# The last of eight loop passes written out behind the loop, without the preparation of a ninth

**Profile.** The page is one execution under the profiler, slowest core; times in us unless marked ns, Lnnn a source line. Parts: engine busy times, 40 slices in busy tenths (PEclk is TensorE's granted clock), DMA queues, the critical chain, the costliest instruction groups (busy, mean ns, idle before and its releaser), DMA issues. The chain is left out here.

```text
span 2123.4 us, 30587 instructions
## 1 busy us (share of the span) xinstructions
PE 1891.6 (89%) x9064; PEld 1468.1 (69%) x9064; DVE 1829.1 (86%) x1967; ACT 1235.3 (58%) x1807; POOL 1321.6 (62%) x590
## 2 busy tenths in 40 slices
PE   6599829999999999999999999999999999999900
PEld 3233227888788788878787878787887788778800
DVE  6556649989998989898988998899888988998869
ACT  3267746566656665656565656565656566655433
POOL 1167758566856685668566866685668566856700
PEclk9899959999999999999999999999999999999955
DMA  9613354123512351235114511451245214421389
GB/s 286 254 41 98 105 217 98 65 69 130 119 65 67 132 119 63 67 135 120 60 65 138 117 62 64 140 112 68 61 142 105 75 59 144 101 79 59 70 297 380
DMA packets 89190, 246.92 MB, mean 116 GB/s; under 512 B 13296, under 2 KB 14320, under 8 KB 77808
## 3 DMA queue, kind: packets, MB, share of 16 engines
q1 hardware_dynamic: 70640, 207.30, 28.6%
q0 software_dynamic: 18176, 37.83, 9.8%
q10 hardware_dynamic: 256, 0.26, 0.1%
HBM read 173.66 MB, written 71.70 MB: 116 GB/s over the span
## 5 line engine op out<-in xcount | busy, mean ns | idle before, releaser
L1015 POOL TENSOR_TENSOR ub_sb<-u_sb,brow_sb 128x1024 f32<-128x1024 f32 x256 | 639.7, 2499 | 409.3 <-DVE a_sb L1105 406.2
L1105 DVE TENSOR_TENSOR_SCAN a_sb<-a_sb,state,ub_sb 128x512 f32<-128x512 f32 x512 | 883.7, 1765 | 9.8 <-issue 7.2
L765 PE MATMUL pm<-xTh,w1l 128*128 128x512 f32 x1024 | 425.1, 415 | 11.4 <-issue 7.0
L765 PE MATMUL pm<-w2h,hl 128*128 128x512 f32 x1024 | 422.9, 413 | 0.0
L767 PE MATMUL pm<-xTh,w1h 128*128 128x512 f32 x1024 | 403.1, 394 | 0.0
L767 PE MATMUL pm<-w2h,hh 128*128 128x512 f32 x1024 | 401.8, 392 | 0.0
L766 PE MATMUL pm<-xTl,w1h 128*128 128x512 f32 x1024 | 399.9, 391 | 0.0
L766 PE MATMUL pm<-w2l,hh 128*128 128x512 f32 x1024 | 398.5, 389 | 0.0
L1076 DVE SCALAR_TENSOR_TENSOR s_acc<-pt,ct_keep,s_acc 128x512 f32<-128x512 f32 x480 | 352.0, 734 | 24.7 <-PE pt L795 23.8
L915 ACT ACTIVATE a_sb<-delta_sb,neg_a_keep 128x512 f32<-128x512 f32 x512 | 330.1, 713 | 6.5
L795 PE MATMUL pt<-m_ident,a_sb 128*128 128x128 f32 x2048 | 307.9, 273 | 22.6 <-DVE a_sb L1105 14.7
(11 more groups left out here) (135 smaller groups left out, 2020.3 us busy)
## 6 DMA issues: line engine op xcount, KB each, us to landing
w_raw<-in_w SPq DMA_DIRECT2D x64, 1024.0 KB
brow_sb<-b_chunks SPq DMA_DIRECT2D x128, 256.0 KB, 4.7
moe_rows<-zeros_sb SPq DMA_DIRECT2D x5, 2048.0 KB, 16.8
xin_sb<-in_x SPq DMA_DIRECT2D x8, 1024.0 KB, 6.3
xn_rows<-xn_sb SPq DMA_DIRECT2D x8, 1024.0 KB, 8.6
delta_chunks<-ln_sb SPq DMA_DIRECT2D x8, 1024.0 KB
u_chunks<-u_now_sb SPq DMA_DIRECT2D x16, 512.0 KB
delta_sb<-delta_chunks SPq DMA_DIRECT2D x8, 1024.0 KB, 8.3
```

The lines of the kernel that those rows point to most:

```text
L765: pe.matmul(out, sl, mh, start=start, stop=False)
L1015: pool.tensor_tensor(ub[:, h], u[:, 2 * h:2 * h + 2, :], brow[:, m % 2:m % 2 + 1, :].to_broadcast([P, 2, CH]), ALU.mult).then_inc(s_["bmul ...
L1105: op = dve.tensor_tensor_scan(abuf[:, m, 2 * h + k, :], abuf[:, m, 2 * h + k, :], ub[:, h, k, :], state[:, ds(col, 1)], ALU.mult, ALU.add)
```

**Starting point.**

| what | value |
|---|---|
| median of 3 runs | 2120.51 us (2120.25 to 2121.52) |
| the profiled execution, its own time | 2124.99 us |
| its span in the profile | 2123.4 us |
| TensorE matmuls busy | 1891.6 us, 89% |
| VectorE busy | 1829.1 us, 86% |
| ScalarE busy | 1235.3 us, 58% |
| GpSimd busy | 1321.6 us, 62% |
| mean granted clock of TensorE | 0.958 of full speed |
| subtractions of `low_x` (L1053), 1955 to 2025 us | 8, 5.4 us busy, 677 ns each |
| scatter-adds behind the loop (L988) | 8, issued from 2005.98 to 2021.81 us |
| first transfer of the last stage issued | 2032.92 us |

**Computes.**

```python
xn = _layernorm(x)                       # x: (2, 2048, 512)
# a recurrence over time, 512 channels, 16 states each
h = a_t * h + b_t                        # a = exp(delta * A), b = delta * B_in * x_conv
s = einsum('btdn,btn->btd', h_all, C_in) + xn * D_param
# a mixture of experts: 4096 tokens, 8 experts, 2 per token, 1024 places each
disp = disp.at[idx[:, s], pos_safe].add(xt * valid)
h = gelu(einsum('ecd,edh->ech', disp, fc1_w) + fc1_b)
eo = einsum('ech,ehd->ecd', h, fc2_w) + fc2_b
y = y + g[:, None] * eo[idx[:, s], pos_safe_l[s]]
out = x + s * silu(y)
```

**Change tried.** The loop makes passes 1 to 6; pass 7 is written out behind it on every engine. The last quarter of pass 7 is built with `last` false, so it has no gathers, turns, copies or subtractions of a ninth expert's rows, and its steps use the banks of `pt` as other quarters do. `begins(e)` and `ends(e)` take the place of the test for an integer.

```diff
--- before.py
+++ after.py
@@ -682,8 +682,15 @@
         def chunks(eng, body):
 
             body(0)
-            with eng.Fori(1, NCH) as e:
+            with eng.Fori(1, NCH - 1) as e:
                 body(e)
+            body(NCH - 1)
+
+        def begins(e):
+            return isinstance(e, int) and e == 0
+
+        def ends(e):
+            return isinstance(e, int) and e == NCH - 1
 
         def quarters(e, eng, quarter):
 
@@ -691,7 +698,7 @@
             quarter(e * NQ, 0, True, False)
             with eng.Fori(1, NQ - 1) as q:
                 quarter(e * NQ + q, q, False, False)
-            quarter(e * NQ + NQ - 1, NQ - 1, False, True)
+            quarter(e * NQ + NQ - 1, NQ - 1, False, not ends(e))
 
         @block.sync
         def _(sp):
@@ -737,7 +744,7 @@
                         sp.dma_start(b2[:], a["fc2_b"][ds(e, 1)].to_broadcast([P, D])).then_inc(s_["b2_in"], 16)
                     weights(it, 1)
                     load_b(it, q, 1)
-                    if first and not isinstance(e, int):
+                    if first and not begins(e):
                         for tb in range(TPC):
                             store_s(tb)
                     for m in range(2, NPQ):
@@ -806,7 +813,7 @@
                 def quarter(it, q, first, last):
                     def step(s):
 
-                        if not (first and isinstance(e, int) and s < LAG):
+                        if not (first and begins(e) and s < LAG):
                             turn_h(e, q, s, first, last)
 
                     pe.wait_ge(s_["w_lo"], 2 * it + 2)
@@ -856,7 +863,7 @@
             chunks(pe, chunk)
 
             for s in range(LAG):
-                turn_h(NCH, 0, s, True, False)
+                turn_h(NCH, 0, s, False, False)
 
         @block.scalar
         def _(act):
@@ -881,8 +888,6 @@
                 return keep["going"][:, ds(e, 1)]
 
             def chunk(e):
-                begins = isinstance(e, int)
-
                 def bias_part(t):
 
                     if t % 4 == 0:
@@ -896,7 +901,7 @@
                     def exp(i):
 
                         m, h = i // 2, i % 2
-                        if h == 0 and not (first and begins):
+                        if h == 0 and not (first and begins(e)):
 
                             act.wait_ge(s_["h_turned"], 16 * it + 4 * m - 12)
                             apart(act, s_["act_at"])
@@ -917,9 +922,9 @@
                         op.then_inc(s_["exp"], 1)
 
 
-                    if not (first and begins):
+                    if not (first and begins(e)):
                         split_w(it, 0)
-                    tokens = first and not begins
+                    tokens = first and not begins(e)
                     lag = 2 if tokens else 0
                     for i in range(LATE + lag):
                         if tokens:
@@ -953,11 +958,7 @@
                 split_x(0, t, pm[:, t % 4, :])
                 if t == 3:
                     split_w(0, 0)
-            chunk(0)
-            with act.Fori(1, NCH) as e:
-                chunk(e)
-            for t in range(TILES):
-                split_x(NCH, t, pt[:, (1 + 2 * t) % 4, :])
+            chunks(act, chunk)
 
         @block.gpsimd
         def _(pool):
```

**Estimate beforehand.** TensorE was taken to pace the last eighth of the main stage, with GpSimd's scatter-adds and their landing closing it. Adds starting 5.0 us earlier gave 2120.5 - 5.0 = 2115.5 us, range 2112.8 to 2118.9 us.

**After the run.** The kernel needs nearly the same time, 0.34% less.

The changed kernel takes 2114.34 us (median of 7 runs, 2111.89 to 2115.05) against 2121.06 us before (median of 7 runs, 2120.25 to 2122.67): a ratio of 0.9966, 95% interval 0.9954 to 0.9977, so 6.7 us less.

The account below looks back on a forecast made before the run.

Parts of the forecast that it names:

- TensorE paces the last quarter: Last eighth of the main stage: the matmul engine sets the pace, busy for all of 1960 to 2000 us.
- GpSimd's adds end the stage: End of main stage: eight back-to-back scatter-adds, the last at 2020.27 us, and their landing close it; next stage about 2033 us.
- the stores do not end last: End of main stage: stores of s move forward too and do not end last; no size given.
- two gathers wait for turns and delay a multiply: GpSimd, last quarter: two gathers wait for transposes, the second until 1996.25 us, so the next multiply starts only at 1997.24 us.
- this multiply then runs against a pair of scans: VectorE, last quarter: the following scan runs against GpSimd's multiply and takes 5.17 us for two in place of 2.44 us.
- the adds would start 5.0 us earlier: GpSimd, stage end: last multiply ends near 2000.4, not 2004.4 us; with the last gather's 1 us gone, adds start 5.0 us earlier.
- the scans' earlier start: VectorE, last quarter: without the gathers the scan starts about 1.3 us earlier, at 1995.5 us, and ends at 1997.9 us.
- 32 transposes cost about 3.5 us of pace: TensorE: removing 32 transposes of the ninth expert's rows saves 4.8 us busy time but, overlapping, about 3.5 us of pace.
- its last tile would be done about 3 us earlier: TensorE finishes its last tile about 3 us earlier, so results are ready and the last add is issued near 2015.2 us.
- Writing the pass out: Loop left one expert earlier: possible cost of written-out code and the saving of register work both counted as zero.
- The way to the other side that was named: Written-out expert: instructions late on several engines at each of three quarters, 3 to 4 us each; near 2126 us; slower 0.07.
- The term that was mis-sized: Behind the adds: the transfer-bound tail stage just shifts, so the sum takes 5.0 us off 2120.5 us.

**Why the prediction was right.**

Predicted were 2115.5 us, 5.0 us less than before; measured were 2114.34 us, 6.7 us less. All times here count from one mark, the start of GpSimd's low-part subtraction of the first-layer weights for the last quarter of pass 7, since the profiled executions already differ by 4.6 us in pass 0 (453.39 and 457.99 us for the same instruction), where the change does nothing.

| kernel | first add | last add | next stage |
|---|---|---|---|
| before | 56.58 | 70.87 | 83.52 |
| pass written out alone | 56.58 | 70.87 | 83.49 |
| and the gathers taken out | 52.67 | 68.00 | 77.75 |
| and the turns taken out instead | 52.94 | 67.31 | 79.91 |
| changed kernel, both out | 51.45 | 65.54 | 76.98 |
| changed kernel without the last adds | none | none | 70.54 |

**The main cause.** The gathers of a ninth expert's rows, which nobody computes, kept GpSimd from the work that ends the main stage: the eight scatter-adds of the last expert's results. With the gathers alone taken out and all of TensorE's, ScalarE's and VectorE's work on the ninth expert's rows left in, the next stage began 5.74 us earlier than with the pass written out alone (83.49 - 77.75), and the kernel took 2114.68 us, against 2122.12 us before in the same set of runs. The changed kernel brings 6.54 us in the trace (83.52 - 76.98) and 6.7 us in the medians.

**What set the pace and what set the end.** It was predicted that TensorE paces the last quarter but that GpSimd's adds end the stage. Right: with the adds left out the next stage began 6.44 us earlier (76.98 - 70.54) and the kernel took 2108.57 us, with TensorE's work and the issue of the stores of `s` unchanged. It was also predicted that the stores do not end last. They do not set the end, but the reason is closer than it was put: in the changed kernel the last store lands at 73.03 us, 0.72 us behind the last add, and the next stage waits 3.95 us more, for GpSimd to drain. The next stage itself just shifted, as predicted (90.5 us to the end before, 90.3 us after).

**How the gathers held the adds up.** It was predicted that two gathers wait for turns and delay a multiply, that this multiply then runs against a pair of scans, and that without the gathers the adds would start 5.0 us earlier. They start 5.13 us earlier. The scans began 1.22 us earlier (predicted 1.3) and took 2.45 us in place of 5.17 us; the last multiply ended 3.94 us earlier (predicted 4.0); the last gather ahead of the adds made up the rest. One step was put down to the wrong removal: the scans' earlier start was told as what happens without the gathers. With the gathers out and the turns in they began at 47.32 us, as before; with the turns out and the gathers in they began at 46.10 us, as in the changed kernel. So the 1.22 us come from TensorE's shorter steps. The shorter scans come with either removal (2.45 and 2.75 us). That VectorE's pair lost 2.7 us, about one multiply of 2.4 us, agrees with the Trainium skill, "SBUF — State Buffer", section "Who interferes with whom": where a VectorE instruction with two SBUF inputs and a GpSimd instruction that reads SBUF want the shared port, one waits for the whole of the other. Here it was the scan that took longer, 4.00 us in place of 1.27, though it had begun 0.52 us ahead of the multiply, which took its usual 2.38 us.

**TensorE's share.** It was predicted that 32 transposes cost about 3.5 us of pace and that its last tile would be done about 3 us earlier. A step with a turn took 3.63 us and takes 3.19 us without, so 0.44 us for each of eight, and VectorE begins the last of the results that the adds send (`part`) 3.07 us earlier. That is what made the last add early enough: with the gathers out and the turns in, the last add waits 1.23 us for this result. Still, on top of the gathers' removal the turns' removal brings only 0.77 us to the next stage (77.75 - 76.98); with the gathers still in it brings 3.58 us (83.49 - 79.91). The two parts do not add up, as they remove the same wait from its two ends.

**Writing the pass out.** Counted as zero, and measured as zero: with that alone the kernel took 2122.36 us against 2122.12 us, ratio 1.000 with an interval of 0.9991 to 1.001. The way to the other side that was named, instructions of the written-out code coming 3 to 4 us late in each quarter, did not show.

**The term that was mis-sized.** The sum let everything behind the adds just shift with their start, by 5.0 us. The next stage came 6.54 us earlier. The last add moved by 5.33 us; the further 1.2 us lie between its issue and the next stage, 12.65 us before and 11.44 us after. Two things in that stretch do not just shift. The last add has landed 7.32 us after its issue before and 6.77 us after it in the changed kernel (0.55 us less), and from the landing to the next stage it is 5.33 us before and 4.67 us after (0.66 us less).

The first is the transfers. These are the mean busy share and the rate of the DMA engines from 1990 to 2040 us in slices of 1.25 us, of the kernel before and then of the one after:

```profile
DMA  0002404201600619989899899999930000079999
GB/s 0 0 7 85 125 0 125 85 0 23 167 20 13 161 49 90 144 123 115 134 100 157 110 131 175 257 256 377 279 69 0 0 0 0 0 118 220 379 342 408
```

```profile
DMA  0000099898989999999910001699999999999999
GB/s 0 0 0 0 0 97 136 113 120 134 100 143 92 136 143 111 198 324 254 344 72 0 0 0 62 195 344 302 336 418 357 379 410 413 397 395 401 385 397 395
```

Once the adds' transfers start, the engines are nearly full until they end, the stores of `s` among them. In the changed kernel the eight adds are issued 2.0 us apart in the mean and land 2.3 us apart, so the transfers bound this stretch as much as the issue does. With the gathers out and the turns in, the last two adds were issued 2.8 us apart and the last landed 5.08 us after its issue; that it found less ahead of it is argued from these times and not shown by a run of its own.

The second is the empty gap behind them, in which nothing is transferred. It is not the adds' landing: their last packet ends at 77.87 us before and the semaphore that counts them is complete at 78.19 us; after, at 71.96 and 72.31 us. GpSimd then drains at the end of the stage, 4.84 us before and 4.18 us after, and the other engines wait for it.

| kernel | last add's issue to its landing | landing to next stage | GpSimd's drain | gathers and adds of the stage |
|---|---|---|---|---|
| before | 7.32 | 5.33 | 4.84 | 144 |
| pass written out alone | 7.29 | 5.33 | 4.84 | 144 |
| and the gathers taken out | 5.08 | 4.67 | 4.18 | 136 |
| and the turns taken out instead | 7.25 | 5.35 | 4.84 | 144 |
| changed kernel, both out | 6.77 | 4.67 | 4.18 | 136 |
| changed kernel without the last adds | none | none | 3.53 | 128 |

The drain goes with the number of indirect transfers (gathers and adds) that GpSimd issued in the stage, 0.65 us for eight, whether gathers or adds are left out. Why it does was not tried and stays open. Another cost goes with a gather just ahead of the adds: the first add's issue takes 2.25 to 2.37 us in the three kernels that have one and 1.60 us in the two that have not.

The runs' medians do not rank the changed kernel, the one with only the gathers out and the one with only the turns out: their intervals overlap. That order rests on one trace of each.

**What to carry to other kernels.**

Look at the last turn of a software-pipelined loop for work that prepares a turn which does not come, and price it on the engine that ends the stage, not on the busiest one. Where a queue of transfers closes a stage, what stands ahead of it in the issuing engine's program, and what that waits for, sets the end, and so does what that engine still does behind the last landing; two removals that lie on one wait are not to be added. Compare traces from a mark inside the stretch, since two executions can already be nearly 5 us apart before it.

**What the runs showed of the hardware.**

- Four 128x128 fp32 transposes in a row show as 0.60 us and 272 ns each, but took 0.44 us of TensorE's pace: the step between two tiles fell from 3.63 to 3.19 us when they were taken out.
- A pair of 128x512 scans on VectorE takes 2.45 us alone and 5.17 us when GpSimd's multiply starts against it; in the two kernels where the turns delayed the gathers the pair that falls beside the stage's last but one multiply took 5.17 and 5.16 us, in the others 2.45 to 2.75 us.
- GpSimd's drain at the end of the stage took 4.84 us behind 144 indirect transfers, 4.18 us behind 136 and 3.53 us behind 128, and where it came last the next stage waited for all of it.
- Written-out code in place of a loop pass, on all five engines, left the first and the last add where they were and moved the next stage's start by 0.03 us.
